# Two graph layers, 128 graphs: W2 before the aggregation, z transposed by DMA, second layer in scaled fp16

**Profile.** One profiled execution on the slowest core, in us unless ns is written; L12 is line 12 of the kernel. 1 busy time (PEld: TensorE's weight loads), 2 busy tenths in 40 slices (PEclk: granted clock), 3 DMA queues, 4 the chain that ended last, 5 costly groups with the idle time before them and its releaser, 6 DMA issues.

```text
span 2612.0 us, 45334 instructions
## 1 busy us (share of the span) xinstructions
PE 2586.0 (99%) x14594; PEld 2089.3 (80%) x14594; DVE 2176.3 (83%) x6161; ACT 980.6 (38%) x1946; POOL 12.8 (0%) x20
## 2 busy tenths in 40 slices
PE   7999999999999999999999999999999999999998
PEld 5888888888888888888888888888888888888886
DVE  8888888888888888888888888888888888888886
ACT  5333333333333333333333333333333333333333
POOL 1000000000000000000000000000000000000000
PEclk8999999999999999999999999999999999999999
DMA  4111111111111111111111111111111111111110
GB/s 155 43 50 44 46 42 47 47 46 42 47 47 46 42 45 49 46 42 46 48 46 42 45 49 46 42 45 50 46 42 44 50 46 42 43 51 46 42 50 17
DMA packets 58318, 124.72 MB, mean 48 GB/s; under 512 B 6384, under 2 KB 22784, under 8 KB 58304
## 3 DMA queue, kind: packets, MB, share of 16 engines
q1 hardware_dynamic: 58048, 123.76, 14.3%
q0 software_dynamic: 256, 0.79, 0.1%
HBM read 90.97 MB, written 33.55 MB: 48 GB/s over the span
## 4 chain that ended last, share of the span: by engine, by line
PE 98%; DVE 1%; DMA 0%; issue 0%; ACT 0%; SPq 0%; DVEq 0%
PE h_ps L305 14%; PE h_ps L306 14%; PE h_ps L311 14%; PE y_ps L305 9%; PE y_ps L311 9%; PE y_ps L306 9%; PE l_ps L305 5%; PE l_ps L306 5%; PE l_ps L311 5%; PE gz_ps L320 2%; PE gz_ps L327 2%; PE gz_ps L321 2%; PE adj_ps L343 1%; PE l_ps L375 1%; PE gx_ps L320 1%; PE l_ps L372 1%
## 5 line engine op out<-in xcount | busy, mean ns | idle before, releaser
L305 PE MATMUL h_ps<-w_hi,gxT_hi 128*128 128x512 f32 x1024 | 417.9, 408 | 0.7 <-DVE w_lo L860 0.7
L305 PE MATMUL y_ps<-w_hi,gzT_hi 128*128 128x512 f32 x1024 | 415.5, 406 | 0.1
L306 PE MATMUL h_ps<-w_lo,gxT_hi 128*128 128x512 f32 x1024 | 406.5, 397 | 0.0
L306 PE MATMUL y_ps<-w_lo,gzT_hi 128*128 128x512 f32 x1024 | 406.0, 396 | 0.0
L797 DVE SCALAR_TENSOR_TENSOR h<-h_ps,dn,b_all 128x512 f32<-128x512 f32 x256 | 192.2, 751 | 158.2 <-PE h_ps L311 151.3
L311 PE MATMUL y_ps<-w_hi,gzT_lo 128*128 128x512 f32 x1024 | 291.9, 407 | 0.0
L311 PE MATMUL h_ps<-w_hi,gxT_lo 128*128 128x512 f32 x1024 | 281.8, 397 | 0.0
L509 ACT ACTIVATE gzT_hi<-gz_ps 128x512 fp32r<-128x512 f32 x256 | 153.2, 599 | 289.2 <-PE gz_ps L327 280.0
L484 ACT ACTIVATE h<-h 128x512 f32<-128x512 f32 x128 | 80.9, 632 | 442.9 <-DVE h L797 442.9
L305 PEld LDWEIGHTS h_ps<-w_hi,gxT_hi 128*128 128x128 f32 x1024 | 193.5, 189 | 54.5 <-issue 1.1
L311 PEld LDWEIGHTS h_ps<-w_hi,gxT_lo 128*128 128x128 f32 x1024 | 193.4, 189 | 47.4
(11 more groups left out here) (107 smaller groups left out, 4974.0 us busy)
## 6 DMA issues: line engine op xcount, KB each, us to landing
x_in<-in_x_pair SPq DMA_DIRECT2D x128, 512.0 KB, 3.6
out<-y_out SPq DMA_DIRECT2D x128, 256.0 KB, 2.0
adj_in<-in_adj_pair SPq DMA_DIRECT2D x128, 128.0 KB, 2.1
stage_a<-in_W0T SPq DMA_DIRECT2D x4, 512.0 KB, 6.6
stage_b<-in_W1T SPq DMA_DIRECT2D x4, 512.0 KB, 9.7
stage_a<-in_W2T SPq DMA_DIRECT2D x4, 512.0 KB, 7.6
b_all<-in_b POOLq DMA_DIRECT2D x1, 512.0 KB, 6.7
b_all<-in_b POOLq DMA_DIRECT2D x1, 256.0 KB, 7.2
```

The lines of the kernel that those rows point to most:

```text
L305: nc.tensor.matmul(ps[:, :], hi[:, k * P:(k + 1) * P], w_hi[k], start=(first and k == 0), stop=False)
L306: nc.tensor.matmul(ps[:, :], hi[:, k * P:(k + 1) * P], w_lo[k], start=False, stop=False)
```

**Starting point.**

| what | value |
|---|---|
| device time, median of 3 runs | 2613.64 us (2613.07 to 2613.9) |
| span of the profiled execution | 2612.0 us |
| TensorE busy | 2586.0 us, 99% |
| VectorE busy | 2176.3 us, 83% |
| ScalarE busy | 980.6 us, 38% |
| chain that ended last, TensorE share | 98% |
| DMA share of 16 engines, rate | 14% in the steady stretch, about 46 GB/s |
| VectorE gzT_lo, z, z_lo, 128x512, each twice a graph | 675, 544, 683 ns each |
| VectorE relu of the second half of h | 427 ns a graph |
| ScalarE z_hi, gzT_hi, 128x512, each twice a graph | 804, 599 ns each |

**Computes.**

```python
# layer 0
deg = jnp.sum(adj, axis=-1, keepdims=True)
agg = jnp.einsum('bij,bjf->bif', adj, x) / jnp.maximum(deg, EPS)
cat = jnp.concatenate([x, agg], axis=2)
x   = _layernorm(x + relu(jnp.einsum('bnf,of->bno', cat, W)), axis=-1)   # W: 512 x 1024

# layer 1
def hypergraph_conv(x, adj, W, b):
    N, C, _ = adj.shape
    H = (adj != 0).astype(x.dtype)
    w = adj.reshape(N, -1)[:, :C]
    xw = jnp.einsum('ncd,hd->nch', x, W)
    Dn = jnp.einsum('nce,ne->nc', H, w);  Dn = jnp.where(Dn > 0, 1.0 / Dn, 0.0)
    Be = H.sum(axis=1);                   Be = jnp.where(Be > 0, 1.0 / Be, 0.0)
    m = Be[:, :, None] * jnp.einsum('nce,nch->neh', H, xw)
    out = Dn[:, :, None] * jnp.einsum('nce,neh->nch', H, m)
    return out + b
h = jax.nn.relu(hypergraph_conv(x, adj, W1, b1))     # W1: 1024 x 512
h = layer_norm(h, gamma, beta)
y = hypergraph_conv(h, adj, W2, b2)                  # W2: 512 x 1024
x = _layernorm(x + (y + x), axis=-1)
```

**Modification.** The second convolution is computed as G (z W2) where it was (G z) W2. z is transposed by two DMA transposes from SBUF to SBUF (one for the high, one for the low part, 256 KB each), which SyncE issues once both parts are written; W2 of graph i-1 is multiplied in iteration i, and its product u is split into u_hi and u_lo in fp16 and aggregated by three matmuls of 512 columns at the end of the iteration. W1, W2, gxT, zT and u are fp16, with power-of-two scales found at the start from the largest weight; layer 0 stays as it was. ScalarE takes over z (one instruction of 1024 columns) and the relu of the second half of h. The normalisation and the store of a graph come two iterations later, G has four buffers and base_y two, and layer 0 has a PSUM bank of its own.

```diff
-        w1_hi = sb("w1_hi", [P, KD, DH], F32R)
-        w1_lo = sb("w1_lo", [P, KD, DH], F32R)
-        w2_hi = sb("w2_hi", [P, KH, D], F32R)
-        w2_lo = sb("w2_lo", [P, KH, D], F32R)
+        w1_hi = sb("w1_hi", [P, KD, DH], F16)
+        w1_lo = sb("w1_lo", [P, KD, DH], F16)
+        w2_hi = sb("w2_hi", [P, KH, D], F16)
+        w2_lo = sb("w2_lo", [P, KH, D], F16)
-        G_hi = sb("G_hi", [P, 2, P], F16)
-        G_lo = sb("G_lo", [P, 2, P], F16)
+        G_hi = sb("G_hi", [P, 4, P], F16)
+        G_lo = sb("G_lo", [P, 4, P], F16)
-        gxT_hi = sb("gxT_hi", [P, D], F32R)
-        gxT_lo = sb("gxT_lo", [P, D], F32R)
+        gxT_hi = sb("gxT_hi", [P, D], F16)
+        gxT_lo = sb("gxT_lo", [P, D], F16)
-        gzT_hi = sb("gzT_hi", [P, DH], F32R)
-        gzT_lo = sb("gzT_lo", [P, DH], F32R)
+        zT_hi = sb("zT_hi", [P, 2, KH, P], F16)
+        zT_lo = sb("zT_lo", [P, 2, KH, P], F16)
+        u_hi = sb("u_hi", [P, D], F16)
+        u_lo = sb("u_lo", [P, D], F16)
-        base_y = sb("base_y", [P, D])
+        base_y = sb("base_y", [P, 2, D])
...
-        gz_ps = [bank("gz_ps0"), bank("gz_ps1")]
-        xw_ps = h_ps[0]
+        u_ps = bank("u_ps")
+        xw_ps = bank("xw_ps")
+        top_ps = [y_ps, u_ps]
...
+
+            def transpose_z(p):
+
+                sp.dma_start_transpose(zT_hi[:, p, :, :], z_hi[:, :]).then_inc(z_transposed[p], 16)
+                sp.dma_start_transpose(zT_lo[:, p, :, :], z_lo[:, :]).then_inc(z_transposed[p], 16)
+
             def store(g, p):
                 sp.wait_ge(y_done, g + 1)
                 sp.dma_start(out[g], y_out[:, p, :]).then_inc(stored[p], 16)
...
+                    load_x(i + X_AHEAD, 1 - e % 2)
+                if within(i, GRAPHS):
+                    z_complete(i)
+                if later(i, 2):
+                    store(i - 2, e % 2)
+                if within(i, GRAPHS):
+                    transpose_z(e % 2)
...
                 a, b = range(KD), range(KD, K0)
                 if later(g, 1):
-                    pe.wait_ge(h_biased[0], g)
+                    pe.wait_ge(xw_lo_done, g)
...
-            def aggregate_z(g, p):
-
-                for n in range(2):
-                    if later(g, 1):
-                        pe.wait_ge(gzT_lo_done[n], g)
-                    cols = slice(n * BANK, (n + 1) * BANK)
-                    pe.wait_ge(z_hi_done, g * 2 + (n + 1))
-                    hi_by_G(gz_ps[n], z_hi[:, cols], p)
-                    pe.wait_ge(z_lo_done, g * 2 + (n + 1))
-                    lo_by_G(gz_ps[n], z_lo[:, cols], p).then_inc(gz_ready[n], 1)
...
-            def layer1_w2(g):
-
-                if later(g, 1):
-                    pe.wait_ge(r1_done, g)
+                nc.tensor.matmul(u_ps[:, :], ones[:, :], v_sum[:, :], start=True, stop=True).then_inc(v_ready, 1)
+
+            def layer1_w2(g, p):
+
+                if later(g, 1):
+                    pe.wait_ge(u_lo_done, g)
                 else:
                     pe.wait_ge(w_lo_done, len(parts))
-                for n in range(2):
-                    ks = range(n * KH // 2, (n + 1) * KH // 2)
-                    pe.wait_ge(gzT_hi_done[n], g + 1)
-                    hi_passes(y_ps, gzT_hi[:, n * BANK:(n + 1) * BANK], [w2_hi[:, k, :] for k in ks],
-                              [w2_lo[:, k, :] for k in ks], n == 0)
-                pe.wait_ge(gzT_lo_done[0], g + 1)
-                lo_passes(y_ps, gzT_lo[:, 0:BANK], [w2_hi[:, k, :] for k in range(KH // 2)], False)
-
-            def layer1_w2_rest(g):
-                pe.wait_ge(gzT_lo_done[1], g + 1)
-                lo_passes(y_ps, gzT_lo[:, BANK:DH], [w2_hi[:, k, :] for k in range(KH // 2, KH)], True).then_inc(
-                    y_ready, 1)
+                    pe.wait_ge(v_copied, 1)
+                pe.wait_ge(z_transposed[p], transposes(g, p))
+                for k in range(KH):
+                    nc.tensor.matmul(u_ps[:, :], zT_hi[:, p, k, :], w2_hi[:, k, :], start=(k == 0), stop=False)
+                    nc.tensor.matmul(u_ps[:, :], zT_hi[:, p, k, :], w2_lo[:, k, :], start=False, stop=False)
+                for k in range(KH // 2):
+                    nc.tensor.matmul(u_ps[:, :], zT_lo[:, p, k, :], w2_hi[:, k, :], start=False, stop=False)
+
+            def layer1_w2_rest(g, p):
+                for k in range(KH // 2, KH):
+                    done = nc.tensor.matmul(u_ps[:, :], zT_lo[:, p, k, :], w2_hi[:, k, :], start=False,
+                                            stop=(k == KH - 1))
+                done.then_inc(u_ready, 1)
+
+            def aggregate_u(g, p):
+
+                if later(g, 1):
+                    pe.wait_ge(r1_done, g)
+                pe.wait_ge(u_hi_done, g + 1)
+                nc.tensor.matmul(y_ps[:, :], G_hi[:, p, :], u_hi[:, :], start=True, stop=False)
+                nc.tensor.matmul(y_ps[:, :], G_lo[:, p, :], u_hi[:, :], start=False, stop=False)
+                pe.wait_ge(u_lo_done, g + 1)
+                nc.tensor.matmul(y_ps[:, :], G_hi[:, p, :], u_lo[:, :], start=False, stop=True).then_inc(y_ready, 1)
...
             def iteration(i, e):
 
                 if within(i + 1, GRAPHS):
                     layer0(i + 1)
-                aggregate_z(i, e)
+                if not later(i, 1):
+                    spread_v()
+                if later(i, 1):
+                    layer1_w2(i - 1, (e + 1) % 2)
                 if within(i + 2, GRAPHS):
                     make_G(i + 2)
-                if not later(i, 1):
-                    spread_v()
-                layer1_w2(i)
-                if within(i + 1, GRAPHS):
-                    aggregate_x1(i + 1, 1 - e)
-                layer1_w2_rest(i)
+                if within(i + 1, GRAPHS):
+                    aggregate_x1(i + 1, (e + 1) % 4)
+                if later(i, 1):
+                    layer1_w2_rest(i - 1, (e + 1) % 2)
                 if within(i + 2, GRAPHS):
                     transpose_adj(i + 2)
                 if within(i + 1, GRAPHS):
                     layer1_w1(i + 1)
-
-            iteration(0, 0)
-            iteration(1, 1)
-            with pe.Fori(2, GRAPHS - 4, 2) as i:
-                for e in range(2):
+                if later(i, 1):
+                    aggregate_u(i - 1, (e + 3) % 4)
...
-            def z_high(g):
+            def z_full(g):
                 act.wait_ge(nbh_done, g + 1)
-                for n in range(2):
-                    if later(g, 1):
-                        act.wait_ge(gz_ready[n], g)
-                    c = slice(n * BANK, (n + 1) * BANK)
-                    nc.scalar.activation(z_hi[:, c], h[:, c], ACT.Identity, bias=nbh[:, :], scale=sdh[:, 1:2]).then_inc(
-                        z_hi_done, 1)
-
-            def gzT_high(g):
-                for n in range(2):
-                    act.wait_ge(gz_ready[n], g + 1)
-                    if later(g, 1):
-                        act.wait_ge(y_ready, g)
-                    c = slice(n * BANK, (n + 1) * BANK)
-                    nc.scalar.activation(gzT_hi[:, c], gz_ps[n][:, :], ACT.Identity).then_inc(gzT_hi_done[n], 1)
+                if later(g, 1):
+                    act.wait_ge(z_lo_done, g)
+                nc.scalar.activation(z[:, :], h[:, :], ACT.Identity, bias=nbh[:, :], scale=sdh[:, 1:2]).then_inc(
+                    z_done, 1)
+
+            def z_high(g, p):
+                act.wait_ge(nbh_done, g + 1)
+                if later(g, 1):
+                    act.wait_ge(z_transposed[1 - p], transposes(g - 1, 1 - p))
+                nc.scalar.activation(z_hi[:, :], h[:, :], ACT.Identity, bias=nbh[:, :], scale=sdh[:, 1:2]).then_inc(
+                    z_hi_done, 1)
+
+            def u_high(g):
+                act.wait_ge(u_ready, g + 1)
+                if later(g, 1):
+                    act.wait_ge(y_ready, g)
+                nc.scalar.activation(u_hi[:, :], u_ps[:, :], ACT.Identity, scale=U_SCALE).then_inc(u_hi_done, 1)
...
 
             def iteration(i, e):
-                root_h(i)
+                if within(i, GRAPHS):
+                    relu(i, 1)
                 if within(i + 1, GRAPHS):
                     xw_high(i + 1)
-                z_high(i)
-                gzT_high(i)
+                if within(i, GRAPHS):
+                    root_h(i)
+                if later(i, 2):
+                    root1(i - 2)
+                if within(i + 1, GRAPHS):
+                    root0(i + 1)
+                if later(i, 2):
+                    normalise_out(i - 2, e % 2)
+                if within(i + 1, GRAPHS):
+                    x1_high(i + 1, (e + 1) % 2)
+                if within(i, GRAPHS):
+                    z_full(i)
+                if within(i + 1, GRAPHS):
+                    gxT_high(i + 1)
+                if later(i, 1) and within(i - 1, GRAPHS):
+                    u_high(i - 1)
+                if within(i, GRAPHS):
+                    z_high(i, e % 2)
                 if within(i + 2, GRAPHS):
```

(295 more changed lines are left out.)

162 lines of the change are left out of this document (80 added, 82 removed).

**After the run.** The edit cost 11.9% of the run time.

The changed kernel takes 2925.55 us (2923.47 to 2927.53), against 2613.36 us before: 1.1191 times as long, 95% interval 1.1175 to 1.1207. The change makes the kernel 12% slower.

A forecast was written before the change was run, and what follows sets the result against it. TensorE, busy 99% of the span, was taken to bound the kernel: 128 graphs of 18.9 us, plus 40 us of start and tail and 15 us of their growth, make 2474 us. It predicted 2470 us, between 2415 and 2610.

The forecast's parts named there:

- The gain on TensorE: Aggregation of z replaced by three fp16 matmuls gains 0.70 us; 48 W1 and W2 matmuls gain 0.8 us a graph.
- one term for waiting: TensorE waiting for x1_lo from VectorE, behind base_y: 0.3 us a graph, making 18.9 us.
- its order gets tighter: VectorE loses about 2 us a graph, keeps about 15 us, and reaches residual0 about 0.7 us after layer 0 ends.
- The prediction's slots: TensorE matmuls of 512 columns: 0.23 us in float32r, 0.216 us in fp16, estimated at 2.4 GHz (granted clock 1.00).
- 1.5 us of work less: TensorE's work a graph falls by 1.5 us to 18.6 us, through the z aggregation and the W1 and W2 matmuls.
- the 18.9 us of the sum: Time of one graph: 18.6 us of TensorE work plus 0.3 us of waiting for x1_lo.
- 15 us were given: Start and tail grow by some 15 us: maxima over W1 and W2, one more stage and a DMA at the end.
- The 0.8 us for the 48 matmuls by W1 and W2: On TensorE, the 48 matmuls gain 0.017 us each in fp16, 0.8 us a graph.
- the 0.23 us that the forecast names: Slot of a float32r matmul of 512 columns on TensorE, set against an estimated 0.216 us in fp16.
- The named way to a slower kernel: Small-piece transposes need some 14 us; TensorE waits 6 us a graph, about 3200 us; chance of slower 0.16.

**Why the prediction was wrong.**

The forecast was 2470 us, and the kernel took 2925.55 us, 1.1191 times the time before (1.1175 to 1.1207). The gain on TensorE came about as forecast; one wait of 2.42 us a graph was left out of the sum, and behind that wait the clock fell.

- **The main cause.** TensorE works in program order, and between the last W2 matmul and W1 it transposes the normalised adj of graph i+2 into the PSUM bank where G of that graph lies. It waits there until ScalarE has written the high part of G (G_hi) and VectorE the low part (G_lo) and the degree sums. The changed kernel evicts G (copies it out of PSUM) on ScalarE only behind the high part of u (u_hi, 0.60 us, which needs the last W2 matmul) and that of z (z_hi, 1.23 us), so the chain from the last W2 matmul over u_hi, z_hi, G_hi and G_lo to the transpose is on the path: 2.42 us of idle TensorE in every graph. With the split of G moved ahead of gxT_hi, u_hi and z_hi, and nothing else changed, the wait was gone and the kernel took 2478.09 us, 0.948 of the time before (0.9465 to 0.9496). A graph took 18.80 us instead of 22.36 us. That the change also makes G later on TensorE did not set the wait, by the trace: G was ready at about 1340.2 us, and ScalarE came to it at 1343.91 us.
- **The step that failed.** The sum had one term for waiting, 0.3 us, and put the wait before the transpose of adj at nothing, without a reason. The prediction said of VectorE that "its order gets tighter", and followed that order from layer 0 to x1_lo only: "I estimate 0.3 us of waiting for x1_lo a graph". That wait was sized well (0.32 us in the trace). But the order was not followed to the next point where TensorE waits, about 1.1 us of its work later (eight matmuls), where the wait is 2.42 us. The prediction says nothing of ScalarE's order. The wait could be read from the diff: both the eviction on ScalarE and the copy on VectorE moved behind the new u work, while the transpose of adj kept its place on TensorE between W2 and W1.
- **The clock.** The prediction's slots were all at the full clock, as before, and it priced no loss of clock. Behind the 2.42 us of idle time the granted clock was at the lower level (1.2 GHz) for part of the next W1 matmuls in more than half of the graphs: 69 of 125 intervals have a mean granted clock of 0.93, the others 1.00. Such a graph took 1.7 us more (23.12 instead of 21.44 us). With the idle time filled by ten matmuls whose product is not used, the clock stayed at 1.00 and the kernel took 2810.74 us (one run). The Trainium skill, TensorE: Matmul & The Clock Gate, section What's actually happening, says that "the default state is throttled, and activity releases the throttle"; the run with the filled wait agrees with it.
- **The gain on TensorE was real.** The fp16 matmuls of 512 columns have a slot of 0.216 us (sixteen of them from 1335.51 to 1338.97 us), as estimated, and float32r ones 0.234 us. The Trainium skill, TensorE: Matmul & The Clock Gate, section Back-to-back issue gap, gives N / 2.4 + 2.5 ns for an isolated matmul at the full clock, by which I estimate 215.8 ns for 512 columns, and about 131 ns for a sustained stream. The stream measured here agrees with the first figure and not with the second. With the wait removed a graph took 18.80 us against 20.11 us before, a gain of 1.31 us, where the forecast had 1.5 us of work less and 0.3 us of waiting, or 1.2 us. Over 125 intervals of the changed kernel: 164 us gained by the shorter work, 330 us lost to the wait (21.44 - 18.80 us a graph) and 115 us to the clock (22.36 - 21.44 us).
- **How near the sum was otherwise.** With the wait removed the kernel came within 8 us of the forecast 2470 us, in part by luck: a graph took 0.1 us less than the 18.9 us of the sum, and start and tail grew by 28 us where 15 us were given. The 0.8 us for the 48 matmuls by W1 and W2 also needs the slot of 0.234 us; from the 0.23 us that the forecast names, less 0.216, come 0.7 us.
- **Start and tail** grew by 16.7 and 12.1 us of span, 29 us together, where 15 us were given. At the start VectorE takes the maximum over W1 (4.42 us) before it splits W1, and TensorE's first W1 matmul starts at 31.1 us instead of 24.6 us; no run shows how the rest of the 16.7 us divides. The transposes account for nearly all that the tail grew by: without them it was 11.7 us shorter.
- **The named way to a slower kernel was the wrong one.** It had the transposes land some 14 us after their issue and TensorE wait for them. They landed 3.2 to 3.3 us after it, about 6 us ahead of their use: the second was issued at 1347.67 us, landed at about 1350.9 us, and the first matmul that waits for both starts at 1356.95 us. With the transposes of all but two graphs left out the kernel still took 2911.79 us, with the same wait of 2.42 us. The Trainium skill, Advanced Engine Details and Errata, section X-Bar Transpose (TRN2), says that transposing DMAs are as fast as regular ones; here a transpose of 256 KB landed in 3.2 us and a plain store of 256 KB in 2.2 us, so the transpose took longer. What of that is rate and what is latency, no run here shows.

**What to carry to other kernels.**

When a change moves work between engines that run in program order, list every wait of the bounding engine (the one that sets the time, here TensorE) over one whole iteration, and for each find what now stands ahead of its releaser (the instruction that ends the wait) on the releasing engine: a small eviction (here 0.27 us) queued behind large ones (0.60 and 1.23 us) can cost more than all that the change saves. A bank shared by two products makes the reader's place in its queue part of TensorE's path. And an idle stretch of TensorE is to be priced above its length, because the matmuls behind it may run at the lower clock (here, at 2.42 us of idle time, 2.64 us a graph for the wait and 0.92 us more for the clock).

**What the runs showed of the hardware.**

- Behind a wait of 2.42 us in every graph the granted clock fell in 69 of 125 graph intervals and stayed at 1.00 in the other 56; what decides between them, no run here shows. With ten more matmuls a graph put on TensorE in place of the wait, the kernel was 115 us faster (one run). The timeline of TensorE in a graph of the changed kernel (one of the 69) shows where the clock falls: the distance between two starts is 0.22 us, then 0.36, then 0.42 us.

```profile
1322.11 0.38 PE L327 MATMUL h_ps<-w_hi,gxT_hi 128*128 128x512 f16 x1
1322.33 0.57 PE L328 MATMUL h_ps<-w_lo,gxT_hi 128*128 128x512 f16 x1
1322.69 0.63 PE L327 MATMUL h_ps<-w_hi,gxT_hi 128*128 128x512 f16 x1
1323.11 0.63 PE L328 MATMUL h_ps<-w_lo,gxT_hi 128*128 128x512 f16 x1
```

- Two transposes of 256 KB a graph, 266,000 packets over 126 graphs, changed the mean interval by 0.02 us (22.36 us with them and 22.34 us without).
